# Top-four expert weights chosen on raw products, norms multiplied on GpSimd

### Which function is being tuned?

```python
q0 = _l2norm(q[..., :HALF]); q1 = _l2norm(q[..., HALF:])
k0 = _l2norm(sub_key0);      k1 = _l2norm(sub_key1)
s0 = jnp.einsum('bshq,kq->bshk', q0, k0)
s1 = jnp.einsum('bshq,kq->bshk', q1, k1)
ts0, ti0 = jax.lax.top_k(s0, DTK)          # DTK = 4 of 32
ts1, ti1 = jax.lax.top_k(s1, DTK)
comb_s = ts0[..., :, None] + ts1[..., None, :]   # 16 pairs a head
comb_i = ti0[..., :, None] * 32 + ti1[..., None, :]
w = softmax(comb_s)
down = expert_down[idx]                    # 256 experts: a larger index is clipped to the last
eh = gelu(einsum('bshkd,bsd->bshk', down, hidden_states))
out = einsum('bshko,bshk->bso', expert_up[idx], eh * w)
```

### Which lines change?

The best four of a segment are chosen on the raw products, which ScalarE copies from PSUM into `s36`; the sentinels grow from 9.0 to 3e38. GpSimd multiplies the copied products by the reciprocal norms into `cosine`, which only the exponential reads. Instead of scaling all 512 kept numbers by their segment's reciprocal sum, VectorE multiplies the two reciprocal sums of each head (`both`), and GpSimd scales 64 numbers with it (`head`) before the outer product. The tail is summed per head (`rest`), scaled by one reciprocal sum, and added per head. The order of ScalarE's step is changed: squares and query copy first, then the root, the copy and the exponential.

```diff
--- before.py
+++ after.py
@@ -1238,7 +1238,7 @@
         with ExitStack() as ctx:
             room = Room(nc, ctx, "f0s")
             PAD = PK + TOP
-            SENT, GONE = 9.0, -9.0
+            SENT, GONE = 3e38, -3e38
             HALF = PH // 2
             qn = [room.sb(f"qn{i}", [P, PG, P]) for i in range(2)]
             sq = [room.sb(f"sq{i}", [P, PG, P]) for i in range(2)]
@@ -1246,13 +1246,16 @@
             ninv = [room.sb(f"ninv{i}", [P, SEG]) for i in range(2)]
             rnorm = [room.sb(f"rnorm{i}", [P, SEG]) for i in range(2)]
             s36 = [room.sb(f"s36_{i}", [P, SEG, PAD]) for i in range(2)]
+            cosine = [room.sb(f"cosine{i}", [P, SEG, PK]) for i in range(2)]
             top8 = room.sb("top8", [P, SEG, 8])
             left = room.sb("left", [P, SEG, PAD])
             kept = [room.sb(f"kept{i}", [P, SEG, PK]) for i in range(2)]
             total = room.sb("total", [P, SEG])
-            share = [room.sb(f"share{i}", [P, SEG]) for i in range(2)]
-            wt = [room.sb(f"wt{i}", [P, SEG, PK]) for i in range(2)]
-            tail = [room.sb(f"tail{i}", [P, 1]) for i in range(2)]
+            share = room.sb("share", [P, SEG])
+            rest = room.sb("rest", [P, PH])
+            both = [room.sb(f"both{i}", [P, PH]) for i in range(2)]
+            tail = [room.sb(f"tail{i}", [P, PH]) for i in range(2)]
+            head = [room.sb(f"head{i}", [P, PH, PE_TOP]) for i in range(2)]
             prod = [room.sb(f"prod{i}", [P, PH, PE_TOP, PK]) for i in range(2)]
             coefT = [room.sb(f"coefT{i}", [P, EC, P]) for i in range(2)]
             ps_n = room.ps("n", [P, SEG])
@@ -1262,11 +1265,13 @@
             ps_o = room.ps("o", [P, C])
...
             @block.scalar
             def _(act):
                 def step(s, u, has):
-                    if has(2):
-                        wait(act, s36_ready, s - 1)
-                        wait(act, kept_ready, s - 3)
-                        act.activation(ps_e[u][:, :, :], s36[u][:, :, 0:PK], ACT.Exp).then_inc(e_ready, 1)
-                    if has(1):
-                        v = 1 - u
-                        wait(act, ninv_ready, s)
-                        wait(act, s36_ready, s - 2)
-                        act.activation(rnorm[v][:, :], ninv[v][:, :], ACT.Sqrt).then_inc(rnorm_ready, 1)
                     if has(0):
                         wait(act, n_ready, s - 1)
                         wait(act, s_ready, s - 1)
@@ -1290,6 +1286,17 @@
                                        scale=qa[:, 0:1]).then_inc(sq_ready, 1)
                         act.activation(qn[u][:, :, :], qT[:, :, bass.ds(s * P, P)], ACT.Identity, bias=qa[:, 1:2],
                                        scale=qa[:, 0:1]).then_inc(qn_ready, 1)
+                    if has(1):
+                        v = 1 - u
+                        wait(act, ninv_ready, s)
+                        wait(act, cos_ready, s - 2)
+                        act.activation(rnorm[v][:, :], ninv[v][:, :], ACT.Sqrt).then_inc(rnorm_ready, 1)
+                        wait(act, s_ready, s)
+                        wait(act, struck, s - 2)
+                        act.copy(s36[v][:, :, 0:PK], ps_s[v][:, :, :]).then_inc(s36_ready, 1)
+                        wait(act, cos_ready, s)
+                        wait(act, kept_ready, s - 2)
+                        act.activation(ps_e[v][:, :, :], cosine[v][:, :, :], ACT.Exp).then_inc(e_ready, 1)
                 steps(act, NT, LAG, step)
 
             @block.tensor
@@ -1323,24 +1330,33 @@
                         last.then_inc(o_ready, 1)
                 steps(pe, NT, LAG, step)
 
+            def halves(i):
+                w4 = kept[i][:, :, :].rearrange("p (h two) k -> p h two k", two=2)
+                return w4[:, :, 0, :], w4[:, :, 1, :]
+
             @block.gpsimd
             def _(pool):
                 def step(s, u, has):
+                    if has(1):
+                        v = 1 - u
+                        wait(pool, s36_ready, s)
+                        wait(pool, rnorm_ready, s)
+                        wait(pool, e_ready, s - 2)
+                        pool.tensor_tensor(cosine[v][:, :, :], s36[v][:, :, 0:PK],
+                                           rnorm[v][:, :].unsqueeze(2).to_broadcast([P, SEG, PK]), ALU.mult).then_inc(cos_ready, 1)
                     if has(2):
-                        w4 = wt[u][:, :, :].rearrange("p (h two) k -> p h two k", two=2)
-                        w0, w1 = w4[:, :, 0, 0:PE_TOP], w4[:, :, 1, :]
+                        w0, w1 = halves(u)
                         shape = [P, PH, PE_TOP, PK]
-                        wait(pool, share_ready, s - 1)
-                        wait(pool, tail_ready, s - 3)
-                        pool.tensor_tensor(wt[u][:, :, :], kept[u][:, :, :], share[u][:, :].unsqueeze(2).to_broadcast([P, SEG, PK]),
-                                           ALU.mult).then_inc(wt_ready, 1)
-                        wait(pool, wt_ready, s - 1)
+                        wait(pool, both_ready, s - 1)
+                        pool.tensor_tensor(head[u][:, :, :], w0[:, :, 0:PE_TOP],
+                                           both[u][:, :].unsqueeze(2).to_broadcast([P, PH, PE_TOP]), ALU.mult).then_inc(head_ready, 1)
+                        wait(pool, head_ready, s - 1)
                         wait(pool, t_ready, s - 3)
-                        pool.tensor_tensor(prod[u][:, :, :, :], w0.unsqueeze(3).to_broadcast(shape),
+                        pool.tensor_tensor(prod[u][:, :, :, :], head[u][:, :, :].unsqueeze(3).to_broadcast(shape),
                                            w1.unsqueeze(2).to_broadcast(shape), ALU.mult).then_inc(prod_ready, 1)
                         wait(pool, prod_ready, s - 1)
                         wait(pool, tail_ready, s - 1)
-                        last_e = prod[u][:, 0, PE_TOP - 1, PK - 1:]
+                        last_e = prod[u][:, :, PE_TOP - 1, PK - 1]
                         pool.tensor_tensor(last_e, last_e, tail[u][:, :], ALU.add).then_inc(tail_in, 1)
                         wait(pool, tail_in, s - 1)
                         pool.tensor_tensor(prod[u][:, 0:HALF, :, :], prod[u][:, 0:HALF, :, :], prod[u][:, HALF:, :, :],
@@ -1350,6 +1366,8 @@
             @block.vector
             def _(dve):
                 def step(s, u, has):
+                    if has(2):
+                        wait(dve, s36_ready, s - 1)
                     if has(1):
                         v = 1 - u
                         wait(dve, n_ready, s)
@@ -1357,20 +1375,7 @@
                         wait(dve, n_clamped, s)
                         wait(dve, rnorm_ready, s - 2)
                         dve.reciprocal(ninv[v][:, :], nmax[:, :]).then_inc(ninv_ready, 1)
-                    if has(3):
-                        v = 1 - u
-                        wait(dve, wt_ready, s - 2)
-                        wait(dve, tail_in, s - 4)
-                        w0 = wt[v][:, :, :].rearrange("p (h two) k -> p h two k", two=2)[:, :, 0, PE_TOP:]
-                        dve.tensor_reduce(tail[v][:, :], w0, AX.XY, ALU.add).then_inc(tail_ready, 1)
                     if has(2):
-                        wait(dve, s_ready, s - 1)
-                        wait(dve, rnorm_ready, s - 1)
-                        wait(dve, e_ready, s - 3)
-                        dve.tensor_tensor(s36[u][:, :, 0:PK], ps_s[u][:, :, :],
-                                          rnorm[u][:, :].unsqueeze(2).to_broadcast([P, SEG, PK]), ALU.mult).then_inc(s36_ready, 1)
-                        dve.wait_ge(sent_ready, 2)
-                        wait(dve, s36_ready, s - 1)
                         for j in range(SEG):
                             last = dve.max(top8[:, j, :], s36[u][:, j, 0:PK])
                         last.then_inc(topped, 1)
@@ -1391,13 +1396,20 @@
                         last.then_inc(struck, 1)
                         wait(dve, struck, s - 1)
                         wait(dve, e_ready, s - 1)
-                        wait(dve, wt_ready, s - 3)
+                        wait(dve, prod_ready, s - 3)
                         dve.scalar_tensor_tensor(kept[u][:, :, :], left[:, :, 0:PK], GONE, ps_e[u][:, :, :],
                                                  ALU.is_equal, ALU.mult).then_inc(kept_ready, 1)
                         wait(dve, kept_ready, s - 1)
                         dve.tensor_reduce(total[:, :], kept[u][:, :, :], AX.X, ALU.add).then_inc(totalled, 1)
                         wait(dve, totalled, s - 1)
-                        dve.reciprocal(share[u][:, :], total[:, :]).then_inc(share_ready, 1)
+                        dve.reciprocal(share[:, :], total[:, :]).then_inc(share_ready, 1)
+                        dve.tensor_reduce(rest[:, :], halves(u)[0][:, :, PE_TOP:], AX.X, ALU.add).then_inc(rest_ready, 1)
+                        wait(dve, share_ready, s - 1)
+                        share2 = share[:, :].rearrange("p (h two) -> p h two", two=2)
```

(15 more changed lines are left out.)

### Where does the old version spend its time?

One profiled execution on the slowest core, in us unless ns is written; L12 is line 12 of the kernel. 1 busy time (PEld: TensorE's weight loads), 2 busy tenths in 40 slices (PEclk: granted clock), 3 DMA queues, 4 the chain that ended last, 5 costly groups with the idle time before them and its releaser, 6 DMA issues. The chain is left out here.

```text
span 2815.4 us, 55777 instructions
## 1 busy us (share of the span) xinstructions
PE 2012.1 (71%) x16773; PEld 1498.4 (53%) x16774; DVE 1730.9 (61%) x6093; ACT 1364.9 (48%) x2560; POOL 956.0 (34%) x756
## 2 busy tenths in 40 slices
PE   0005899923876663284776777758989999999999
PEld 0002455512366663242333333447878888888888
DVE  6987777738378887774666666776423333333346
ACT  0025899933555451363666666743324434434432
POOL 4011999965058774203222222151710000000044
PEclk9998899966968776596888888978999999999999
DMA  9904877710400000059999999810246666666533
GB/s 378 413 19 162 212 209 212 219 62 5 155 1 0 0 0 4 24 184 223 302 302 304 297 301 301 250 48 4 102 149 234 232 211 239 228 216 243 219 98 113
DMA packets 249235, 483.86 MB, mean 172 GB/s; under 512 B 29105, under 2 KB 137266, under 8 KB 236082
## 3 DMA queue, kind: packets, MB, share of 16 engines
q1 hardware_dynamic: 223282, 394.54, 43.5%
q0 software_dynamic: 25856, 88.11, 10.1%
HBM read 336.26 MB, written 146.28 MB: 171 GB/s over the span
## 5 line engine op out<-in xcount | busy, mean ns | idle before, releaser
L2030 DVE SCALAR_TENSOR_TENSOR mb_full<-mb_u,mb_sg 128x512 f32<-128x512 f32 x152 | 105.0, 691 | 306.3 <-ACT mb_sg L2003 306.3
L1865 POOL DMA_INDIRECT m_y<-m_y_sorted,m_slots x64 | 64.2, 1003 | 669.4 <-issue 669.4
L869 ACT ACTIVATE a1a_prob<-a1a_neg,a1a_nmax 128x256 f32<-128x256 f32 x512 | 232.5, 505 | 4.8 <-PE a1a_tp L819 3.4
L512 PE MATMUL mb_g<-mb_xt,mb_wgu 128*128 128x256 f16 x1824 | 225.3, 274 | 8.2 <-DMA mb_wgu<-m_w_parts 5.6
L512 PE MATMUL mb_u<-mb_xt,mb_wgu 128*128 128x256 f16 x1824 | 225.2, 274 | 0.0
L802 PE MATMUL a1a_pps<-a1a_pstack,a1a_stack 64*128 64x256 f16 x512 | 112.0, 307 | 156.3 <-DVE a1a_raw L858 82.7
L869 ACT ACTIVATE a0a_prob<-a0a_neg,a0a_nmax 128x128 f32<-128x128 f32 (+1 forms) x512 | 202.2, 448 | 32.3 <-DVE a0a_nmax L928 21.2
L512 PE MATMUL mb_y<-mb_wdn,mb_act 128*128 128x256 f16 x1824 | 205.2, 273 | 0.0
L819 PE MATMUL a1a_tp<-a1a_identf,a1a_prob 128*128 128x128 f32 x1024 | 190.6, 315 | 14.4 <-ACT a1a_prob L869 13.2
L512 PEld LDWEIGHTS mb_g<-mb_xt,mb_wgu 128*128 128x128 f16 x1824 | 178.8, 98 | 29.9 <-issue 5.8
L512 PEld LDWEIGHTS mb_u<-mb_xt,mb_wgu 128*128 128x128 f16 x1824 | 179.0, 98 | 21.4
(11 more groups left out here) (383 smaller groups left out, 5168.8 us busy)
## 6 DMA issues: line engine op xcount, KB each, us to landing
mb_wgu<-m_w_parts SPq DMA_DIRECT2D x38, 2048.0 KB, 8.8
a_pos<-a1a_raw SPq DMA_DIRECT2D x256, 257.0 KB, 6.5
a1a_pos<-a_pos SPq DMA_DIRECT2D x256, 256.0 KB, 5.8
emb_ring<-in_table SPq DMA_DIRECT2D x58, 866.5 KB, 10.7
mb_wdn<-m_w_parts SPq DMA_DIRECT2D x38, 1024.0 KB, 5.7
a0a_raw<-in_m_w POOLq DMA_DIRECT2D x24, 1024.0 KB, 8.3
m_w_parts<-a0a_part POOLq DMA_DIRECT2D x24, 1024.0 KB, 5.3
m_x_sorted<-f0q_zero SPq DMA_DIRECT2D x1, 9728.0 KB, 30.5
```

The lines of the kernel that those rows point to most:

```text
L512: last = pe.matmul(out, stationary(s, k), moving(m, k), start=j == 0, stop=j == len(pairs) - 1)
L869: last = act.activation(prob[v % 2][:, rows_of[t]], neg[v % 4][:, rows_of[t]], ACT.Exp, bias=nmax[v % 4][:, t:t + 1], scale=-1.0)
L1865: pool.indirect_dma_start(self.y[i][:, n, :], None, self.y_sorted[:, :], bass.IndirectOffsetOnAxis(ap=self.slots[:, n, i:i + 1], axis=0))\
L2030: dve.scalar_tensor_tensor(full[j % 2][:, :, :], pu[j % 2][:, :, :], 1.0 / WSCALE, sg[j % 2][:, :, :], ALU.mult, ALU.mult).then_inc(a_done, 1)
```

### What were the times without the change?

| | before |
|---|---|
| median of 3 runs | 2813.7 us (2811.78 to 2823.4) |
| profiled execution, its own time | 2817.02 us |
| its span in the trace | 2815.4 us |
| TensorE busy in the span | 2012.1 us, 71% |
| VectorE busy | 1730.9 us, 61% |
| ScalarE busy | 1364.9 us, 48% |
| GpSimd busy | 956.0 us, 34% |
| mean granted TensorE clock | 0.882 of full speed |

### Did it help?

The kernel now needs 1.3% less time.

| | before | after |
|---|---|---|
| median | 2815.7 us (4 runs) | 2781.1 us (4 runs, 2777.1 to 2783.4) |
| ratio, 95% interval | | 0.9872 (0.9847 to 0.9897) |
| span of the profiled execution | 2815.4 us | 2780.5 us |
| first `f0s_nmax` to last add to `h` | 789.0 to 1098.7 us | 789.4 to 1060.1 us |
| one step of the stage | 9.17 us | 7.97 us |

A forecast was written before the change was run, and what follows sets the result against it. VectorE was taken to bind: 9.16 - 0.49 - 0.78 + 0.40 = 8.3 us a step. 32 steps by 0.86 us save 27 us, filling the pipeline costs about 1 us, giving 2788 us, range 2780 to 2801.

The forecast's parts named there:

- VectorE binds: In the stage of 32 token tiles, VectorE sets the step before, busy 7.94 of 9.16 us, and still after.
- its product with the norms: VectorE's product of scores and norms goes away: 0.68 us with an estimated gap of 0.1, 0.78 us off the step.
- its wait for GpSimd: VectorE's wait for GpSimd's scaled weights before the tail sum goes away, 0.49 us off a step.
- two small operations: VectorE gains two operations on 128x8, about 0.2 us each with their gaps, 0.40 us added to a step.
- GpSimd, ScalarE and TensorE fit under that: Per step GpSimd takes 7.9 us, ScalarE about 7 and TensorE 6.24 busy, all below VectorE's 8.3.
- The direction: Whole kernel faster by over 0.5%: chance 0.80; within 0.13, slower 0.07.
- The filling of the pipeline: Filling the stage's pipeline costs about 1 us more, through the added copy and multiply.
- tail sum: VectorE's new sum reads as many numbers as the old one, 0.35 us, so no change.
- The ring: Exponential, GpSimd's multiply and outer product hand-overs close, adding 1.05 us: step 9.35 us, kernel 2820; chance of slower 0.07.

### Where the prediction was right and where it failed

The forecast said: VectorE binds, it loses its product with the norms and its wait for GpSimd, it gains two small operations, 9.16 - 0.49 - 0.78 + 0.40 = 8.3 us a step; GpSimd, ScalarE and TensorE fit under that; 2788 us. The direction and the engine were right, but the step came to 7.97 us. What failed is the sum for VectorE: the new work was put at 0.40 us where it took 0.24, and the wait that goes away at 0.49 where 0.58 went. The filling of the pipeline also had the wrong sign. So 26 us of gain were forecast and 36 came by the ratio, which puts the kernel at 2777.7 us on the 2813.7 that the forecast started from, below its range of 2780 to 2801.

**The main cause.** The stage's 32 steps run at VectorE's pace, and its step fell from 9.17 to 7.97 us; 31 intervals of 1.20 us are 37 us, and the kernel became 34.6 us faster by the medians (ratio 0.9872, 0.9847 to 0.9897). It took both halves. With the norms half alone (raw products copied and chosen on, cosines on GpSimd) the step was 8.41 us, and GpSimd was full, with its old scaling of 512 numbers and the new cosines in one step, and VectorE waited for it. With the scaling half alone (one scale a head on 64 numbers, the tail summed on VectorE) the step was 8.87 us, and GpSimd waited over 2 us a step for VectorE. So the gains are 0.76 and 0.30 us alone and 1.20 together: the lighter scaling is worth 0.30 us by itself but 0.44 once the product is gone, since it also makes room on GpSimd.

**That GpSimd fits under VectorE held.** GpSimd was put at 7.9 us. Its intervals from start to start add up to 7.67 us where nothing holds it (3.71 + 0.29 + 2.30 + 1.00 + 0.37, the 1.00 from the kernel with the norms half alone), and to 7.82 in every second step, where VectorE's `both` overlaps the cosine and ends only after it. That leaves little room under 7.97: with VectorE's tail sum and its scaling left out as well, 0.31 us of its work, the step fell only to 7.90 us, and in 21 of 31 steps GpSimd's chain, held `both` included, was what took the time. But in the changed kernel it is VectorE that leads. With GpSimd's 1.05 us multiply by the norms left out the step stayed at 7.98 us, and GpSimd waited 1.0 us longer. The ring that was named as the strongest way to end slower, which would have added that multiply to the step, did not form: ScalarE waits for the cosines, but VectorE needs the exponentials only after the next step's maxima and strikes, and never waits for them.

**The terms that failed: the new work and the wait.** Means of the start-to-start intervals of VectorE over 21 steps (window 850 to 1050 us before, 850 to 1025 after; the step there was 9.23 and 8.02 us):

| from start to start, us | before | after | change | forecast |
|---|---|---|---|---|
| reciprocal of the norms, with the wait for GpSimd | 0.75 | 0.17 | -0.58 | -0.49 |
| product with the norms | 0.79 | none | -0.79 | -0.78 |
| tail sum | 0.27 | 0.21 | -0.06 | 0 |
| the two new 128x8 operations | none | 0.24 | +0.24 | +0.40 |
| maxima | 1.67 | 1.60 | -0.06 | 0 |
| `memset` to coefficients, with the wait for TensorE | 0.43 | 0.36 | -0.07 | 0 |
| add to `h` | 0.37 | 0.47 | +0.10 | 0 |
| sum of these | | | -1.22 | -0.87 |

The largest miss is "about 0.2 us each with their gaps" for the two small operations. They took 0.141 and 0.096 us from start to start, though they last 199 and 160 ns, because each waits only for a result of two operations before it (the sum starts 0.17 us after the reciprocal, which it doesn't wait for; `both`, which does, started 0.29 us after it where the sum between them was left out), and here a VectorE operation that doesn't wait for its predecessor starts before that ends (in one step `both` ran from 902.73 to 902.97 us, and `tail` started at 902.90). I had added gaps to durations where the intervals are shorter than the durations. The same error sits in the wait: the profile's idle time of 0.49 us counts from the end of the reciprocal, but the operation that now follows it starts 0.08 us before that end, so the interval shrank by 0.58. The rest is small and partly cancels.

**The filling of the pipeline had the wrong sign.** It was put at about 1 us more. From the first clamp of the norms to the first outer product it is 12.0 us before and 10.7 after, and from the last outer product to the last add to `h` 13.4 and 12.8: together 1.9 us less. A part of it can be read in the two traces: from the first tile's reciprocal of the sums to its outer product it is 1.46 us before, with the old scaling of 1.05 us between them, and 0.99 after. The rest was not taken apart.

So about 0.33 us on each of 31 steps, 10 us, and 3 us at the ends are missing in the forecast; 4 us come back in the two traces, nearly all in the later stages, which the change doesn't touch; why is open.

### What carries over to other kernels?

Cost an operation that is added to or taken from a full in-order engine by start-to-start intervals in the timeline of its neighbours, not by duration plus gap: here two small operations cost 0.24 us where that sum gave 0.40, and removing a sum behind a reciprocal brought 0.09 us of its interval of 0.21. When work moves from one engine to another, add up both engines' steps before and after: the move alone filled GpSimd and stopped at 8.41 us, and only together with a lighter scaling there did it reach 7.97. An engine at 94% busy need not bind, as leaving out 1.05 us of its work showed. Who waits for whom is a hint and no proof: GpSimd's wait for `both` was in half of the steps a wait for its own cosine.

### What did the runs show of the hardware?

A VectorE multiply with two inputs in SBUF that falls into GpSimd's cosine ends only after it. `both`, 128x8 from `share` twice, takes 0.15 us by itself. In the changed kernel's steady steps every second `both` starts about 0.83 us after the cosine (in one step the cosine from 901.90 us for 1.05, `both` from 902.73 for 0.24) and ends 0.01 to 0.04 us after the cosine's end; those of the other steps start when the cosine has ended (the next one from 909.73 us for 1.05, `both` from 910.89 for 0.15).

With the cosine left out every `both` took 150 to 153 ns. The longest hold in the changed kernel is at its start, where `tail`, a multiply of the same size, lasted 0.97 us, to 0.02 us after the cosine's end; `both` had started 0.01 us after the cosine and was not held:

```profile
806.46 1.08 POOL L1345 TENSOR_TENSOR f0s_cosine<-f0s_s,f0s_rnorm 128x512 f32<-128x512 f32 x1
806.47 0.15 DVE L1409 TENSOR_TENSOR f0s_both<-f0s_share 128x8 f32<-128x8 f32 x1
...
806.59 0.97 DVE L1412 TENSOR_TENSOR f0s_tail<-f0s_rest,f0s_share 128x8 f32<-128x8 f32 x1
```

The Trainium skill, "SBUF — State Buffer", section "Who interferes with whom", says that a VectorE instruction with two SBUF inputs contends with a GpSimd instruction that reads SBUF. The trace agrees for `both` and `tail`. The hold cost the changed kernel next to nothing, since in a steady step it makes `both` 0.09 us longer but the two operations together took 0.24 us from start to start with the cosine and 0.24 without it. But it kept the kernel without VectorE's tail from gaining more: there `both` lasted up to 0.53 us, and VectorE started its next operation up to 0.44 us after `both`, against 0.12 where nothing held it. The clamp, the reciprocals and the sums, with one input, show no such spread (the reciprocal 252 to 254 ns in all 32 steps).
